# Sixteen places for tile results instead of eight, with destinations kept apart from the rows, in a two-layer graph and mixture-of-experts kernel

## The chip, the cores and the metric

The kernel runs on one core of one Trainium2 chip. The metric is the device time of one execution in microseconds (us), the median of the runs. TensorE (PE) multiplies, VectorE (DVE) and ScalarE (ACT) work on tiles in SBUF and PSUM, GpSimd (POOL) here only issues indirect DMAs (scatters by a list of row numbers), and SyncE (SP) issues nearly all other DMAs, strictly in the order of its program.

## The reference

Two layers work on x of 8 batches x 1024 nodes x 128 numbers, with one 1024 x 1024 adjacency matrix for each batch. Each layer is a graph part and then a feed-forward part with 8 experts, of which each token takes the best 2. In layer 0 the attention is computed and never used.

```python
def gnn0(x, adj):                       # layer 0
    h = x @ W_w.T + W_b
    hp = leaky_relu(adj @ h, 0.2)
    c = sigmoid(concat([x, hp]) @ gate_w.T + gate_b)
    return c * x + (1 - c) * hp
def ffn0(x):                            # hidden width 256
    xn = layernorm(x) * gamma + beta
    w = softmax(top2(xn @ Wr + br))
    return sum_e w[e] * (gelu(xn @ W1[e] + b1[e]) @ W2[e] + b2[e])
def gnn1(x, adj):                       # layer 1
    return prelu(adj @ (x @ W.T + b), alpha)
def ffn1(x):                            # hidden width 512, router on x itself
    w = top2(softmax(x @ Wr + br)); w = w / w.sum()
    xe = layernorm(x) * ln_g[e] + ln_b[e]
    return sum_e w[e] * (gelu(xe @ W1[e] + b1[e]) @ W2[e] + b2[e])
x = x + gnn0(layernorm(x), adj)
x = x + ffn0(layernorm(x))
x = x + gnn1(layernorm(x), adj)
x = x + ffn1(layernorm(x))
```

## The kernel before

Each layer has two stages, and each engine runs one program in which the order is written out by hand; semaphores alone tie the engines together.

**Graph stage** (`graph(l)` on every engine), a loop over the 8 batches. PE transposes the normalised rows, multiplies them with the weights and then with the adjacency (`aggregate`, line 722, 16 matmuls of 512 columns a batch); ACT and DVE normalise, gate and combine into `x3`, and DVE chooses the two experts of each token. `rows` and `route_2` on DVE fill `zrow` (the row, its number `tid`, its weight) and `idx` (where it goes). POOL then issues 16 indirect DMAs a batch (`send`, line 1428), which scatter the rows into `zq`, sorted by expert. The adjacency of batch b is in `adjs[(b + l) % 2]`, loaded by SP in `load_adj` (line 347). In layer 0 `hT_evac(b, 1)` comes ahead of `rows(b - 1)` on DVE (lines 1256 and 1257).

**Expert stage** (`experts(l)`), a loop over 71 tiles of 256 rows. For each tile SP loads the rows and their destinations from `zq` into a ring of 12 places `zrb` (line 429), PE transposes them (`turn`, 817 or 822), multiplies up (838 or 841), ACT applies gelu (619), PE multiplies down (855 or 860), ACT adds the bias (627), PE transposes back (870), DVE scales by the weight into a place `ye` (`y_evac`, line 1376), and POOL scatters the two halves to `yq` (`give_back`, line 1439). `y_evac` of tile i stands in DVE's turn i + 3. In layer 1 DVE also splits the hidden rows into two float16 parts (1364 and 1367). The first 32 tiles (`EARLY`) need only the rows of batches 0 to 4, and so begin before POOL has sent all batches. The results of batches 0 to 4 are complete once tile 46 is back (`CLEAR` = 47).

**Rings.** A scatter reads its destinations out of the row's own place in `zrb`, so SP may load tile i only when the scatter of tile i - 12 has landed (line 428), and `y_evac` waits for that of tile i - 8 (line 1374), as `ye` has 8 places: four in the upper quarter of `adjs[l]`, four in `dif`.

**From layer 0 to layer 1.** From turn 59 on (`NEXT_X`) DVE does five steps a turn of what layer 1 begins with (`ahead`: add the results of batches 0 and 1 to x, line 1036, statistics and norm). ACT normalises batch 0 in turn 66 (`NEXT_LN`). SP's `graph(1)` loads the results of batch 2, waits in `tiles_back` (line 372) until every tile of layer 0 is back, since four places of `ye` lie in `adjs[0]`, and only then loads the adjacency of batch 1 there. The end: SP waits for the last tile of layer 1, loads the results of batches 5 to 7, DVE adds them (lines 1417 and 1419), ACT's queue stores `out`.

Of the kernel before, what the change touches and what calls it, by code (L numbers as in the profile page):

```python
# [18 lines left out]
P = 128  # L19
D = 128  # L20
NB = 8
# [28 lines left out]
NEXT_HI, NEXT_B1, NEXT_X, NEXT_LN = 39, 51, 59, 66  # L50
XRING, BESIDE = 4, (3, 5)
WRING = 4
ZRING, YRING = 12, 8
# [34 lines left out]
def moe_gnn(nc, x, adj, params, w1_0, w2_0, w1_1, w2_1, out):  # L88
# [5 lines left out]
    with ctx:  # L94
# [33 lines left out]
        zrb = sb("zrb", [P, ZRING, HALVES, ROW])  # L128

# [44 lines left out]
        class Stage:  # L174

            def __init__(self, l):
# [5 lines left out]
                self.ye = [a.rearrange("p (s f) -> p s f", s=HALVES) for a in  # L182
                           [piece(6144 + 256 * i, 6400 + 256 * i) for i in range(4)]
                           + [alias(dif, 256 * i, 256 * i + 256) for i in range(4)]]
                self.zTe = [piece(7168 + 256 * i, 7424 + 256 * i) for i in range(2)]
                if l == 1:
                    self.zTe = [a.bitcast(f16) for a in self.zTe]
                self.yT = [piece(7680 + 256 * i, 7936 + 256 * i) for i in range(2)]
# [62 lines left out]
        zr_in, y_st = [sem(f"zr_in{i}") for i in range(ZRING)], [sem(f"y_st{i}") for i in range(ZRING)]  # L251
# [3 lines left out]
        def uses(l, i):  # L255

            return l * len(range(i % ZRING, NTILES, ZRING)) + i // ZRING + 1

        def back(l, i):

            return 32 * uses(l, i)

        def arrived(l, i):

            return 16 * uses(l, i)
# [52 lines left out]
        def _(sp):  # L318
# [17 lines left out]
            def load_x(l, b):  # L336
                load_rows(l, b)
                if l == 1:
                    load_results(b, 0)
                    load_results(b, 1)  # L340
# [9 lines left out]
            def load_first_adj(t):  # L350

                sp.dma_start(adjs[1][:, t, :], adj[t, :, :]).then_inc(LY[1].adj_in[0][t // 2], 16)
# [17 lines left out]
            def tiles_back(l, n):  # L370
                for i in range(n - ZRING, n):
                    sp.wait_ge(y_st[i % ZRING], back(l, i))
# [11 lines left out]
            def graph(l):  # L384
# [21 lines left out]
            def experts(l):  # L406
# [4 lines left out]
                for i in range(NTILES):  # L411
# [11 lines left out]
                    if i == CLEAR + ZRING:  # L423
# [3 lines left out]
                    if i >= ZRING:  # L427
                        sp.wait_ge(y_st[i % ZRING], back(l, i - ZRING))
# [7 lines left out]
                    if l == 0:  # L436
# [6 lines left out]
                        if 0 <= k < 2 * T and k % 2 == 0:  # L443
                            load_first_adj(k // 2)
# [4 lines left out]
                        if i in (CLEAR + ZRING, CLEAR + ZRING + 1):  # L449
                            load_results(0, i - CLEAR - ZRING)  # L450
# [1057 lines left out]
```

## Time and profile before

| what | us |
|---|---|
| median of 3 runs (lowest, highest) | 875.86 (874.41, 876.17) |
| time of the profiled execution | 876.54 |
| its span, first to last instruction | 874.4 |
| POOL busy | 562.4 (64%) |
| PE busy | 723.2 (83%) |

The profile is one execution. Its span is the time from the first to the last instruction; the execution's own time is 2.1 us longer. POOL's busy time leaves out the 0.30 us between two indirect DMAs, so a POOL that never waits shows about three quarters busy.

### The profile page before, as it was taken

What the parts mean: (1) busy time and instruction counts of PE and PEld (TensorE: products, weight loads), DVE (VectorE), ACT (ScalarE), POOL (GpSimd) and SP (SyncE); (2) the same over time, 40 slices, a digit from 0 to 9 for tenths busy, and PEclk for the clock granted to TensorE, in tenths of its full rate; (3) what the DMA queues carried; (4) which work ended last, traced back from release to release, by engine and by line L of the source; (5) the groups of instructions that cost most, each with busy time, mean ns of one, the idle gap of its engine ahead of it and who ended that gap; (6) DMA issues with size and microseconds to landing.
All of it is one profiled execution on the core that took longest, in us unless ns stands there. A gap on an engine that the chain in (4) does not pass through costs nothing.

```text
span 874.4 us, 16136 instructions
## 1 busy us (share of the span) xinstructions
PE 723.2 (83%) x4348; PEld 527.1 (60%) x4348; DVE 626.1 (72%) x2207; ACT 511.2 (58%) x1168; POOL 562.4 (64%) x544
## 2 busy tenths in 40 slices
PE   4899888892958899897899998973959999999950
PEld 3545444451746778786555544532858999999940
DVE  5477777688824446366578899888947888888875
ACT  2255555426736778677624445635747888888830
POOL 0007666667777777777504677777777877777870
PEclk9999999995879999999999999995989999999985
DMA  9549777624125577884397998752114454537627
GB/s 367 226 160 377 289 284 262 259 85 133 50 71 156 157 214 212 258 252 152 114 410 282 365 355 316 268 148 78 45 59 119 132 161 135 168 114 217 194 95 294
DMA packets 97669, 175.61 MB, mean 201 GB/s; under 512 B 14064, under 2 KB 60144, under 8 KB 97584
## 3 DMA queue, kind: packets, MB, share of 16 engines
q1 hardware_dynamic: 79152, 134.71, 46.3%
q0 software_dynamic: 17280, 35.69, 11.6%
q10 hardware_dynamic: 1152, 4.19, 1.2%
q8 instruction: 40, 0.66, 0.3%
q14 instruction: 45, 0.37, 0.1%
HBM read 122.30 MB, written 52.23 MB: 200 GB/s over the span
## 4 chain that ended last, share of the span: by engine, by line
PE 43%; POOL 23%; DVE 10%; issue 10%; DMA 7%; ACT 6%; SPq 0%; POOLq 0%; DVEq 0%; ACTq 0%
POOL zq L1428 15%; PE bank L722 11%; PE bank L841 9%; PE bank L860 9%; POOL yq L1439 8%; PE bank L706 3%; ACT dif L533 2%; ACT n L483 2%; PE bank L870 2%; DMA yq<-dif,zrb 2%; DMA zrb<-zq 2%; PE bank L838 2%; PE bank L691 2%; PE bank L822 2%; PE bank L855 1%
## 5 line engine op out<-in xcount | busy, mean ns | idle before, releaser
L1428 POOL DMA_INDIRECT zq<-zrow,idx x256 | 259.2, 1012 | 205.2 <-DVE idx L1136 126.8
L722 PE MATMUL bank<-adj,h 128*128 128x512 f32 x512 | 240.9, 611 | 1.1 <-DVE h L1069 1.1
L1439 POOL DMA_INDIRECT yq<-adj,zrb x144 | 152.6, 1060 | 43.9 <-issue 39.6
L1439 POOL DMA_INDIRECT yq<-dif,zrb x140 | 150.4, 1074 | 42.7 <-issue 40.2
L722 PEld LDWEIGHTS bank<-adj,h 128*128 128x128 f32 x512 | 94.7, 197 | 91.9 <-issue 90.3
L619 ACT ACTIVATE adj<-bank,b1tab 128x256 f32<-128x256 f32 x284 | 111.6, 475 | 5.9 <-PE bank L841 3.9
L841 PE MATMUL bank<-adj,wmem 128*128 128x256 f16 x852 | 108.4, 279 | 1.2 <-ACT adj L639 1.2
L860 PE MATMUL bank<-adj,wmem 128*128 128x256 f16 x852 | 105.7, 274 | 0.0
L627 ACT ACTIVATE adj<-bank,params 128x256 f32<-128x256 f32 x142 | 67.3, 474 | 56.3 <-PE bank L860 41.6
L1367 DVE TENSOR_TENSOR adj<-adj 128x512 f16<-128x512 f32 x142 | 91.4, 685 | 0.0
L619 ACT ACTIVATE adj<-bank,params 128x256 f32<-128x256 f32 x142 | 59.5, 470 | 51.8 <-PE bank L838 51.2
L860 PEld LDWEIGHTS bank<-adj,wmem 128*128 x852 | 83.8, 98 | 9.6
L841 PEld LDWEIGHTS bank<-adj,wmem 128*128 x852 | 82.2, 100 | 11.1 <-issue 1.5
L838 PE MATMUL bank<-adj 128*128 128x256 f32 x284 | 77.2, 396 | 6.9 <-DVE adj L1357 6.9
L1357 DVE TENSOR_SCALAR adj<-bank,params 128x256 f32<-128x256 f32 x71 | 38.5, 542 | 55.3 <-PE bank L817 55.3
L1376 DVE TENSOR_SCALAR adj<-bank,zrb 128x128 f32<-128x128 f32 x144 | 43.8, 346 | 46.4 <-PE bank L870 45.8
L855 PE MATMUL bank<-adj 128*128 128x256 f32 x284 | 73.6, 382 | 0.0
L1376 DVE TENSOR_SCALAR dif<-bank,zrb 128x128 f32<-128x128 f32 x140 | 42.6, 346 | 38.0 <-PE bank L870 37.5
L870 PE MATMUL bank<-params,adj 128*128 128x128 f32 x284 | 55.3, 277 | 5.0 <-ACT adj L627 2.6
L1364 DVE CAST adj<-adj 128x512 f16<-128x512 f32 x142 | 56.7, 430 | 2.3 <-ACT adj L619 2.2
L838 PEld LDWEIGHTS bank<-adj 128*128 128x128 f32 x284 | 50.5, 198 | 12.9 <-DVE adj L1357 8.6
L483 ACT ACTIVATE n<-xin,ln_m,ln_r 128x128 f32<-128x128 f32 x128 | 50.9, 482 | 9.7 <-DVE std L970 6.5
(213 smaller groups left out, 1076.4 us busy)
## 6 DMA issues: line engine op xcount, KB each, us to landing
adj<-in_adj_dram SPq DMA_DIRECT2D x60, 1024.0 KB, 10.3
zrb<-zq SPq DMA_DIRECT2D x142, 130.0 KB, 3.1
yin<-yq SPq DMA_DIRECT2D x18, 512.0 KB
xs<-x SPq DMA_DIRECT2D x16, 512.0 KB, 7.7
xin<-xs SPq DMA_DIRECT2D x12, 512.0 KB
adj<-yq SPq DMA_DIRECT2D x10, 512.0 KB, 5.0
xin<-in_x_dram SPq DMA_DIRECT2D x8, 512.0 KB, 8.1
zq<-zrow,idx POOLq DMA_INDIRECT x256, 3.6
```

Of the source, the lines that this page charges most:

```text
L483: ins = act.activation(dst[:, t, :], src[:, t, :], ACT.Identity, bias=ln_m[:, i, t:t + 1], scale=ln_r[:, i, t:t + 1])
L619: ins = act.activation(stage[l].h32[k if l else i % 4][:, 256 * c:256 * c + 256], hid_ps[k][c // 2][:, 256 * (c % 2):256 * (c % 2) + 256], ...
L722: ins = pe.matmul(acc[hf][:, :], h[j][:, t, 0:D], adjs[(b + l) % 2][:, t, 512 * hf:512 * hf + 512], start=(t == 0), stop=(t == T - 1))
L838: ins = pe.matmul(o, stage[0].w[i % WRING][:, c * P:c * P + P], zTe[k], start=True, stop=True)
L841: ins = pe.matmul(o, w1q[:, ds(e, 1), w, c * P:c * P + P], zTe[k][:, 256 * v:256 * v + 256], start=(n == 0), stop=(n == 2))
L855: ins = pe.matmul(yT_ps[:, 0:TILE], stage[0].w[i % WRING][:, HID[0] + c * P:HID[0] + c * P + P], stage[0].h32[i % 4][:, 256 * c:256 * c + ...
L860: ins = pe.matmul(yT_ps[:, 0:TILE], w2q[:, ds(e, 1), w, c * P:c * P + P], h16[i % 4][:, v, 256 * c:256 * c + 256], start=(c == 0 and n == ...
L870: ins = pe.transpose(y_ps[:, s * P:s * P + P], yT[i % 2][:, s * P:s * P + P], ident)
L1367: tt_(o[:, 1, 512 * hf:512 * hf + 512], src[:, 512 * hf:512 * hf + 512], o[:, 0, 512 * hf:512 * hf + 512], ALU.subtract).then_inc(y.h16, 1)
L1376: ins = V.tensor_scalar(buf.ye[i % YRING][:, s, :], y_ps[:, s * P:s * P + P], zr[i % ZRING][:, s, D + 1:D + 2], None, ALU.mult)
L1428: pool.indirect_dma_start(out=zq[l], out_offset=bass.IndirectOffsetOnAxis(ap=idx[b % 2][:, t, k:k + 1], axis=0), in_=zrow[b % 2][:, t, k, ...
L1439: pool.indirect_dma_start(out=yq[l], out_offset=bass.IndirectOffsetOnAxis(ap=zr[i % ZRING][:, s, D:D + 1].bitcast(u32), axis=0), in_=stage ...
```

## The change

The places `ye` become 16 (`YRING`), in `dif`, in a new buffer `yeb` and in `x3` (layer 0) or in a piece of `adjs[1]` and `n1T` (layer 1); no place is left in `adjs[0]`. `y_evac` first copies the two destinations of each row into a new ring `dest`, so a row's place, of which there are now 8 (`ZRING`), is free as soon as `y_evac` has read it, not when the scatter has landed. In layer 0 `zTe` and `yT` move to the lower half of `adjs[0]`. SP loads the last three eighths of batch 1's adjacency beside tiles 68 to 70, and the other five after the last tile has been transposed back, with no wait for the scatters. The results of batches 0 and 1 are loaded after all 71 row loads; those of batch 5 and later wait for all tiles. DVE's `ahead` starts at turn 66 with 12 steps a turn, ACT's part at turn 69. In layer 1, `combine` of batches 0 and 1 waits for the tiles whose results lie in `x3`. In layer 0 `rows` comes ahead of `hT_evac(b, 1)`.

```diff
+LASTS_AT, ADJ_FREE = CLEAR + 12, 5
-NEXT_HI, NEXT_B1, NEXT_X, NEXT_LN = 39, 51, 59, 66
-XRING, BESIDE = 4, (3, 5)
+NEXT_HI, NEXT_B1, NEXT_X, NEXT_LN = 39, 51, 66, 69
+XRING, BESIDE = 4, (3, 12)
-ZRING, YRING = 12, 8
+ZRING, YRING = 8, 16
...
-                self.ye = [a.rearrange("p (s f) -> p s f", s=HALVES) for a in
-                           [piece(6144 + 256 * i, 6400 + 256 * i) for i in range(4)]
-                           + [alias(dif, 256 * i, 256 * i + 256) for i in range(4)]]
-                self.zTe = [piece(7168 + 256 * i, 7424 + 256 * i) for i in range(2)]
+                in_x3 = [alias(a, 0, 1024) for a in x3] if l == 0 else [piece(6144, 7168), n1T[:, :]]
+                in_dif = quarters(alias(dif, 0, 1024))
+                self.ye = in_dif[:3] + quarters(yeb[:, :]) + quarters(in_x3[0]) + quarters(in_x3[1]) + in_dif[3:]
+                at = 7168 if l else 4096
+                self.zTe = [piece(at + 256 * i, at + 256 * i + 256) for i in range(2)]
...
             def load_x(l, b):
                 load_rows(l, b)
                 if l == 1:
+                    if b == EARLY_B:
+                        tiles_back(0, NTILES)
                     load_results(b, 0)
                     load_results(b, 1)
...
-                else:
-                    load_results(2, 0)
-                    load_results(2, 1)
-                    tiles_back(0, NTILES)
-                load_adj(l, 1)
+                    load_adj(0, 1)
...
-                    if i == CLEAR + ZRING:
+                    if l == 1 and i == LASTS_AT:
                         tiles_back(l, CLEAR)
                     if i >= ZRING:
-                        sp.wait_ge(y_st[i % ZRING], back(l, i - ZRING))
+                        sp.wait_ge(y.y_done, i - ZRING + 1)
                     sp.dma_start(zr[i % ZRING], zq[l][ds(row[i % 8], TILE), :].rearrange("(s p) f -> p s f", p=P))\
...
-                        if i in (CLEAR + ZRING, CLEAR + ZRING + 1):
-                            load_results(0, i - CLEAR - ZRING)
-                        if i in (NEXT_X + 6, NEXT_X + 7):
-                            load_results(1, i - NEXT_X - 6)
+                        if ADJ_FREE <= i - NTILES + T:
+                            load_eighth(1, i - NTILES + T)
...
+                if l == 0:
+                    tiles_back(0, CLEAR)
+                    for b in range(2):
+                        load_results(b, 0)
+                        load_results(b, 1)
+                    sp.wait_ge(y.y_ps, NTILES)
+                    for t in range(ADJ_FREE):
+                        load_eighth(1, t)
+                    load_results(2, 0)
+                    load_results(2, 1)
...
                         if b >= 2:
                             dve.wait_ge(y.x3_stored[j], 16 * (b // 2))
+                        elif l == 1:
+                            for i in range(7 + 4 * b, 11 + 4 * b):
+                                dve.wait_ge(y_st[i], back(0, NTILES - YRING + (i - NTILES) % YRING))
...
+                    if l == 0:
+                        write(rows(b - 1))
                     hT_evac(b, 1)
-                    write(rows(b - 1))
+                    if l == 1:
+                        write(rows(b - 1))
...
                     if i >= YRING:
-                        dve.wait_ge(y_st[(i - YRING) % ZRING], back(l, i - YRING))
+                        dve.wait_ge(y_st[i % YRING], back(l, i - YRING))
+                    if l == 0 and i in (7, 11):
+                        dve.wait_ge(y.x3_stored[i // 11], 16 * (NB // 2))
+                    V.tensor_copy(dest[:, i % YRING, :], zr[i % ZRING][:, :, D].bitcast(u32))
...
-                            out_offset=bass.IndirectOffsetOnAxis(ap=zr[i % ZRING][:, s, D:D + 1].bitcast(u32), axis=0),
-                            in_=stage[l].ye[i % YRING][:, s, :], in_offset=None).then_inc(y_st[i % ZRING], 16)
+                            out_offset=bass.IndirectOffsetOnAxis(ap=dest[:, i % YRING, s:s + 1], axis=0),
+                            in_=stage[l].ye[i % YRING][:, s, :], in_offset=None).then_inc(y_st[i % YRING], 16)
```

## Rows read from the trace of the kernel before

**Rows 1.** The page: shares of the chain that ended last, by engine.
```profile
PE 43%; POOL 23%; DVE 10%; issue 10%; DMA 7%; ACT 6%; SPq 0%; POOLq 0%; DVEq 0%; ACTq 0%
```
**Rows 2.** Timeline of POOL: start, duration, instruction, [idle before it and releaser].
```profile
186.97 0.96 POOL L1428 DMA_INDIRECT zq<-zrow,idx  x1 [4.78 <-DVE idx L1136]
...
249.43 0.95 POOL L1439 DMA_INDIRECT yq<-adj,zrb  x1 [0.30 <-issue]
...
428.91 1.25 POOL L1439 DMA_INDIRECT yq<-dif,zrb  x1 [0.30 <-issue]
469.51 0.95 POOL L1428 DMA_INDIRECT zq<-zrow,idx  x1 [39.35 <-DVE idx L1136]
...
493.26 0.95 POOL L1428 DMA_INDIRECT zq<-zrow,idx  x1 [2.54 <-DVE idx L1136]
...
646.19 0.95 POOL L1439 DMA_INDIRECT yq<-adj,zrb  x1 [0.30 <-issue]
```
**Rows 3.** Timeline of POOL, its last instruction.
```profile
853.42 0.96 POOL L1439 DMA_INDIRECT yq<-dif,zrb  x1 [0.30 <-issue]
```
**Rows 4.** Timeline of DVE, the expert stages and their ends.
```profile
241.63 0.61 DVE L1376 TENSOR_SCALAR dif<-bank,zrb 128x128 f32<-128x128 f32 x2 [0.54 <-PE bank L870]
...
243.80 0.61 DVE L1376 TENSOR_SCALAR dif<-bank,zrb 128x128 f32<-128x128 f32 x2 [0.54 <-PE bank L870]
256.12 0.54 DVE L1357 TENSOR_SCALAR adj<-bank,params 128x256 f32<-128x256 f32 x1 [11.71 <-PE bank L817]
...
395.52 0.17 DVE L966 SCALAR_TENSOR_TENSOR ln_r<-ln_t,ln_r 128x8 f32<-128x8 f32 x1
...
420.02 0.61 DVE L1376 TENSOR_SCALAR dif<-bank,zrb 128x128 f32<-128x128 f32 x2 [1.35 <-PE bank L870]
422.97 0.61 DVE L1376 TENSOR_SCALAR dif<-bank,zrb 128x128 f32<-128x128 f32 x2 [2.34 <-PE bank L870]
...
433.64 2.48 DVE L1036 TENSOR_TENSOR xin<-xin,yin 128x1024 f32<-128x1024 f32 x2
436.15 1.65 DVE L1038 BATCH_NORM_STATS2 st<-xin 128x6 f32<-128x128 f32 x8
...
655.64 0.61 DVE L1376 TENSOR_SCALAR adj<-bank,zrb 128x128 f32<-128x128 f32 x2 [11.25 <-PE bank L870]
```
**Rows 5.** Timeline of PE: the second aggregation of layer 1.
```profile
446.49 3.90 PE L722 MATMUL bank<-adj,h 128*128 128x512 f32 x5
```
**Rows 6.** Landing times (min/median/max) of give-backs, row loads and adjacency loads.
```profile
DMA to landing us min/median/max: 2.2/3.0/5.6
...
DMA to landing us min/median/max: 2.1/3.1/4.9
...
DMA to landing us min/median/max: 5.0/10.3/19.0
```
**Rows 7.** Timeline of ACT: tiles with a weight conversion beside them, then a normalisation.
```profile
332.53 0.84 ACT L619 ACTIVATE adj<-bank,params 128x256 f32<-128x256 f32 x2 [0.40 <-PE bank L838]
...
335.54 0.84 ACT L619 ACTIVATE adj<-bank,params 128x256 f32<-128x256 f32 x2 [0.49 <-issue]
...
404.65 3.17 ACT L483 ACTIVATE n<-xin,ln_m,ln_r 128x128 f32<-128x128 f32 x8
```
**Rows 8.** The chain that ended last, one piece: start, us, what.
```profile
392.15 4.07 DMA yin<-yq
```
**Rows 9.** Windows: us, busy (count) of PE, PEld, DVE, ACT, POOL, clock, DMA.
```profile
657.00:836.00 179.00, 179.00 (x1751) 162.67 (x1750) 147.02 (x349) 145.33 (x349) 142.43 (x121) 1.00 0.52 152
```
**Rows 10.** Groups between 700 and 800 us: count | busy us, mean ns | idle before.
```profile
L1439 POOL DMA_INDIRECT yq<-dif,zrb x33 | 39.2, 1187 | 10.1 <-issue 9.4 <-DVE adj L1376 0.3 <-DVE dif L1376 0.3
```
**Rows 11.** Timeline of POOL and of DVE at the same moment, a small strided copy.
```profile
202.29 0.96 POOL L1428 DMA_INDIRECT zq<-zrow,idx  x1 [0.30 <-issue]
...
202.53 0.17 DVE L1125 COPY zrow<-rt_w 128x8 f32<-128x8 f32 x1
```
**Rows 12.** Timeline of DVE: the large copy inside `rows` in layer 0.
```profile
134.51 0.69 DVE L1197 COPY zrow<-zrow 128x1024 f32<-128x1024 f32 x1
```

More of the change, by code:

```diff
@@ L128, in moe_gnn @@
         zrb = sb("zrb", [P, ZRING, HALVES, ROW])
+        dest = sb("dest", [P, YRING, HALVES], u32)
+        yeb = sb("yeb", [P, 1024])
         xin = [sb(f"xin{i}", [P, T, D]) for i in range(XRING)]
@@ L181, in __init__ @@
                             for i in range(4)]
-                self.ye = [a.rearrange("p (s f) -> p s f", s=HALVES) for a in
-                           [piece(6144 + 256 * i, 6400 + 256 * i) for i in range(4)]
-                           + [alias(dif, 256 * i, 256 * i + 256) for i in range(4)]]
-                self.zTe = [piece(7168 + 256 * i, 7424 + 256 * i) for i in range(2)]
+                quarters = lambda a: [a[:, 256 * i:256 * i + 256].rearrange("p (s f) -> p s f", s=HALVES) for i in range(4)]
+                in_x3 = [alias(a, 0, 1024) for a in x3] if l == 0 else [piece(6144, 7168), n1T[:, :]]
[3 more added lines that the diff above has]
+                self.zTe = [piece(at + 256 * i, at + 256 * i + 256) for i in range(2)]
                 if l == 1:
                     self.zTe = [a.bitcast(f16) for a in self.zTe]
-                self.yT = [piece(7680 + 256 * i, 7936 + 256 * i) for i in range(2)]
+                self.yT = [piece(at + 512 + 256 * i, at + 768 + 256 * i) for i in range(2)]
                 self.w = [piece(2048 + 2 * HID[0] * i, 2048 + 2 * HID[0] * (i + 1)) for i in range(WRING)]
@@ L249, in moe_gnn, with uses @@
         LY = [Layer(0), Layer(1)]
-        zr_in, y_st = [sem(f"zr_in{i}") for i in range(ZRING)], [sem(f"y_st{i}") for i in range(ZRING)]
+        zr_in, y_st = [sem(f"zr_in{i}") for i in range(ZRING)], [sem(f"y_st{i}") for i in range(YRING)]
         f_x, f_y = sem("f_x"), [sem(f"f_y{i}") for i in range(len(ylast))]
         f_sum, f_out = sem("f_sum"), sem("f_out")
-        def uses(l, i):
-            return l * len(range(i % ZRING, NTILES, ZRING)) + i // ZRING + 1
+        def uses(l, i, ring):
+            return l * len(range(i % ring, NTILES, ring)) + i // ring + 1
         def back(l, i):
-            return 32 * uses(l, i)
+            return 32 * uses(l, i, YRING)
         def arrived(l, i):
-            return 16 * uses(l, i)
+            return 16 * uses(l, i, ZRING)
         def sent(b):
@@ L348, in load_adj, with load_eighth @@
                                  adj[b * T + 2 * c:b * T + 2 * c + 2, :, :].rearrange("t p i -> p t i")).then_inc(y.adj_in[j][c], 16)
-            def load_first_adj(t):
-                sp.dma_start(adjs[1][:, t, :], adj[t, :, :]).then_inc(LY[1].adj_in[0][t // 2], 16)
+            def load_eighth(b, t):
+                sp.dma_start(adjs[1 - b][:, t, :], adj[b * T + t, :, :]).then_inc(LY[1].adj_in[b][t // 2], 16)
             def load_weights():
@@ L370, in tiles_back @@
             def tiles_back(l, n):
-                for i in range(n - ZRING, n):
-                    sp.wait_ge(y_st[i % ZRING], back(l, i))
+                for i in range(n - YRING, n):
+                    sp.wait_ge(y_st[i % YRING], back(l, i))
             def load_last(b, part):
@@ L443, in experts @@
                         if 0 <= k < 2 * T and k % 2 == 0:
-                            load_first_adj(k // 2)
+                            load_eighth(0, k // 2)
                         if k == 1:
@@ L459, in experts @@
                             sp.dma_start(xlast[b], xs_v[1][b * P:(b + 1) * P, :, :]).then_inc(f_x, 16)
-                        k = i - CLEAR - ZRING
+                        k = i - LASTS_AT
                         if 0 <= k < 2 * EARLY_B:
                             load_last(*divmod(k, 2))
+                if l == 0:
[8 more added lines that the diff above has]
+                    load_results(2, 1)
             for l in range(2):
@@ L720, in aggregate @@
                     if t % 2 == 0 and hf == 0:
-                        pe.wait_ge(y.adj_in[j][t // 2], 16 * (b // 2) + (32 if l == 1 and j == 0 else 16))
+                        pe.wait_ge(y.adj_in[j][t // 2], 16 * (b // 2) + (32 if l == 1 else 16))
                     ins = pe.matmul(acc[hf][:, :], h[j][:, t, 0:D], adjs[(b + l) % 2][:, t, 512 * hf:512 * hf + 512],
```

## The prediction, made before the changed kernel ran

> **What bounds the kernel now.** The page first: PE has 43% of the chain that ended last and POOL 23% [rows 1], so neither is the bound throughout, and one goes stage by stage. Then POOL's timeline, where the brackets are to be looked at [rows 2]. POOL waits 4.78 us for DVE ahead of batch 5's sends, at 186.97; from there to its last give-back of layer 0 at 428.91 no bracket names a wait of more than a fraction of a microsecond for another engine. So POOL leaves layer 0 at 430.2, whatever PE does. Then it idles 39.35 us, since layer 1's first rows must first be made, waits 2.54 us ahead of batch 1 at 493.26, and from there is never without work until its last instruction at 853.42 [rows 3]. Behind that come only the last loads, sums and stores, which the change leaves alone.
>
> So two things set the time: when layer 1's graph stage begins, and how long POOL's work from 493.26 on takes. The first hangs on the end of layer 0's expert stage, for which I read DVE's timeline [rows 4]. Left alone, a tile takes 243.80 - 241.63 = 2.17 us; after eight tiles DVE waits 11.71 us, as no scatter is back; the last `y_evac` ends at 423.6. POOL gives back 71 tiles in (428.91 - 249.43) / 141 = 1.273 us an instruction, 2.55 us a tile [rows 2]. Tiles of 2.17 us are thus held to POOL's pace by the rings, and only the depth of the rings says how far PE may be ahead at the end.
>
> **The rings in layer 0.** `y_evac` of tile i now waits for tile i - 16, and a row's place for no scatter. Tile 7 ends at 244.4 [rows 4]; tiles 8 to 15 follow at 2.17 us. Tile 16 would be evacuated near 262.6, and tile 0 is back at 249.43 + 1.27 + 3.0 = 253.7 (landing, [rows 6]), so nothing stops there. Up to tile 63 there are 56 tiles, 8 of them with a weight conversion or bias that makes them 335.54 - 332.53 = 3.01 us [rows 7]: 244.4 + 56 x 2.17 + 8 x 0.84 = 372.6. The ring allows tile 63 at 249.43 + 95 x 1.273 (the second half of tile 47) + 3.0 = 373.4. I take 373.5.
>
> **The handover.** From DVE's turn 66, in which tile 63 is evacuated, the new order costs time. SP issues the last row load once tile 62 is evacuated, near 371, then an eighth of the adjacency, then batch 0's results, which land 4.1 us after issue [rows 8], about 377. DVE stands until then, 3.5 us. Two additions are 2.48 us, the statistics 1.65, two norm steps of 0.2 each [rows 4]: 381.4. Turn 67: 1.1 us for its tile (two instructions of 0.6 and 0.5), eleven norm steps 2.2, and the wait for batch 1's results, issued behind the additions at 379.5 and there about 385; one addition 1.24. Turns 68 and 69: 2.3 us for the tiles, the second addition 1.24, statistics 1.65, thirteen norm steps 2.6, and about 2 us for ACT, which spends 3.17 on normalising batch 0 [rows 7] in its turn 69: near 395.5. Then the last four tiles, held by PE and ACT at 1.35 + 0.61 = 1.96 us each, as they are now [rows 4]: last `y_evac` about 402 instead of 423.6. **Term: -21.6 us.**
>
> **Does layer 1 stay that much earlier?** Batch 1's adjacency: three eighths are there by then, five go out at 401, and even with the 10.3 us median of such loads [rows 6] they land by 414; PE wants them at 446.49 - 21.6 = 424.9 [rows 5]. Batch 2's results stand behind those five on SP and land near 411 to 413; DVE wants them at 433.64 - 21.6 = 412.0 [rows 4]: 0 to 1.5 us late, where now they are early. I take +0.5. The tiles in `x3` (55 to 62) are back by 249.43 + 125 x 1.273 + 3.0 = 411.6 and wanted after 420. POOL still gives back until 430.2 and has batch 0's sends at 469.51 - 21.6 = 447.9: its idle time shrinks from 39.35 to 18 us and stays idle. All tiles of layer 0 are back at 433; batch 5's results, which wait for that, are asked for after 445. So the shift reaches 493.26 and every send behind it.
>
> **Layer 1's rings.** DVE waits 11.25 us for tile 8, until 655.64 [rows 4], and PE is then busy 179.00 of 179.00 us [rows 9]. Sixteen places take that stall away, and PE would end 10.7 us earlier. But POOL, never idle, can't. What changes for it is its neighbour: an indirect DMA takes 0.95 us at 646.19, where DVE stands, and beside layer 0's tiles, but 1187 ns beside layer 1's [rows 2, 10]. With the stall gone some seven cheap ones become dear (7 x 0.237 = +1.7); with PE and DVE ending further ahead, some 13 at the end become cheap (-3.1). **Term: -1.4 us.** Bounds: POOL falls into step with PE's tile of 179.00 / (1751 / 30 matmuls) = 3.07 us, where it now averages (853.42 - 646.19) / 141 x 2 = 2.94: 62 x 3.07 + 8 x 2.52 - 70 x 2.94 = +4.7; or all of PE's stall is won, -10.7.
>
> **The added copies.** 142 small copies on DVE, which is 147.02 / 179.00 = 82% busy in layer 1's tiles [rows 9] and less in layer 0's: hidden, at 0.17 us each. What they do to POOL: a small strided copy at 202.53 leaves the send that began at 202.29 at 0.96 us [rows 11]. That is the nearest row, so 0; the bound is 1187 - 950 = 237 ns each.
>
> The Trainium skill (SBUF — State Buffer, "Who interferes with whom") says that POOL writes its DMA descriptors through a port that a VectorE instruction in a two-port mode locks for its whole length, a copy of 32-bit numbers within SBUF among them. The 1187 against 950 ns agree with it, the small copy of rows 11 doesn't; by the rule every added copy would lock POOL out, which is rival (d).
>
> **The hT order.** `rows`, with a copy of 0.69 us [rows 12] and 0.9 in all, now stands ahead of hT. DVE's sum is the same; PE's product from hT comes 0.9 us later and is wanted behind `route_2`, 1.5 us of small steps later; it just fits. I take +0.3 in POOL's start at 186.97, bounds -1 and +1.5.
>
> **Row places 12 to 8.** A load is issued when tile i - 8 is evacuated, four tiles or 8.7 us ahead of its use, and lands in 3.1, at most 4.9 [rows 6]: nothing.
>
> **Sum** against the profiled execution's 876.54: -21.6 + 0.5 - 1.4 + 0.3 = 854.3; the median of the runs is 0.7 below that execution, so 853.7.
>
> **The rivals.**
> (a) The handover costs more. Two loads of results stand one behind the other in DVE's path. If each needs 10.3 us, as the adjacency loads do [rows 6], instead of 4.1, the last tile is 12.4 us later: 866. For it: eighths of the adjacency go out right ahead. Against: 4.07 us beside such traffic [rows 8].
> (b) The stall in layer 1 is won in full: 853.7 - 9.3 = 844.4. For: PE is busy throughout behind it. Against: POOL has no idle time.
> (c) The change doesn't do what it says: layer 1 begins, but its second batch waits as long as now, since its adjacency stands on SP behind two batches of results and the last transpose. The gain would be the 1.4 us of the rings: 874. It needs the eighths to land at 446 instead of 414. Against: 10 us to spare.
> (d) Slower: each destination copy holds POOL up as the float16 steps do. POOL sets the pace for about 47 copies of layer 0 and 71 of layer 1; 118 x 0.237 = 28 us, so 881.7. It decides from 22.2 / 118 = 0.19 us a copy. For: POOL never idles there. Against: rows 11.
>
> **Numbers.** Forecast, 849 to 860 around 854: 0.60. (a), 860 to 869: 0.20. (b), 842 to 849: 0.12. (c), 869 to 875: 0.03. (d): 0.05. The range to hold 8 in 10 is 845 to 867. A difference under 0.2% can't be told from none here; faster 0.94, same 0.01, slower 0.05.
>
> **What would show it.** Last `y_evac` of layer 0 near 402, with POOL's last give-back still at 429. PE's second aggregation of layer 1 near 425 with no wait for `adj`. POOL idle 18 us between the layers. DVE's waits of 11.71 and 11.25 us gone, yet POOL's stretch from batch 1's first send to its last instruction still about 359 us (853.42 - 493.26 = 360.2 now). The forecast falls if that stretch changes by over 5 us, if DVE waits over 8 us at a time for `yin`, or if POOL's instructions beside layer 0's tiles rise above 0.96 us.

## The result, and the profile after

The changed kernel takes 855.07 us (median of 4 runs, 854.05 to 855.82), beside 875.13 us (4 runs) for the kernel before: a ratio of 0.977 [0.9745, 0.9794]. Forecast were 854.0 and 845 to 867. The profiled execution took 855.62 us, 20.9 less than the one of before. Later the same changed kernel ran again (e12 below) and took 850.8 us, so the times of kernels that were not measured beside each other are not to be compared within 4 us; below, each ratio is against the kernel before measured beside it.

The page of the changed kernel, its span and the shares of the chain that ended last [rows 1]:

```profile
span 853.4 us, 16280 instructions
PE 47%; DVE 21%; POOL 12%; ACT 9%; issue 7%; DMA 4%; POOLq 0%; SPq 0%; ACTq 0%; DVEq 0%
```

POOL's timeline of the changed kernel, the lines that answer to [rows 2] and [rows 3]: batch 5's first send in layer 0, the first and the last give-back of layer 0, the first sends of layer 1's batches 0 and 1, the last instruction.

```profile
179.80 0.96 POOL L1448 DMA_INDIRECT zq<-zrow,idx  x1 [3.14 <-DVE idx L1147]
...
242.91 0.96 POOL L1459 DMA_INDIRECT yq<-dif,dest  x1 [0.31 <-issue]
...
424.57 0.96 POOL L1459 DMA_INDIRECT yq<-yeb,dest  x1 [0.30 <-issue]
449.81 0.96 POOL L1448 DMA_INDIRECT zq<-zrow,idx  x1 [24.27 <-DVE idx L1147]
...
473.57 0.95 POOL L1448 DMA_INDIRECT zq<-zrow,idx  x1 [2.54 <-DVE idx L1147]
...
834.45 0.96 POOL L1459 DMA_INDIRECT yq<-yeb,dest  x1 [0.31 <-issue]
```

Set against the lines of before, they divide the gain. Batch 1's first send came 493.26 - 473.57 = 19.7 us earlier. POOL's stretch from there to its last instruction is 834.45 - 473.57 = 360.9 us, where it was 360.2: -0.7. Behind it 853.4 - 834.45 = 19.0 us are left, where they were 874.4 - 853.4 = 21.0: +2.0. Together 21.0 us. The first line shows what the sum did not hold: already at batch 5 of layer 0, before the first expert tile, POOL is 186.97 - 179.80 = 7.2 us earlier, and its wait for DVE is 3.14 instead of 4.78 us.

Not all of these 7.2 us come from the change. POOL's very first send, in the kernel before, in the changed kernel and in a second profile of the changed kernel (e12):

```profile
65.35 1.20 POOL L1428 DMA_INDIRECT zq<-zrow,idx  x1 [64.90 <-DVE idx L1136]
```

```profile
64.48 1.21 POOL L1448 DMA_INDIRECT zq<-zrow,idx  x1 [64.03 <-DVE idx L1147]
```

```profile
61.94 1.21 POOL L1448 DMA_INDIRECT zq<-zrow,idx  x1 [61.49 <-DVE idx L1147]
```

The two profiles of one kernel differ by 2.5 us there. Counted from its own first send, batch 5 comes after 121.6 us in the kernel before and after 115.3 in the changed one, so 6.3 us are the change and 0.9 are the start. Places in different profiles are therefore also compared below as counted from the profile's own first send.

DVE's timeline of the changed kernel at the handover, which answers to [rows 4] and [rows 8]: tile 63's `y_evac`, the additions of batch 0's results, the last tile, the additions of batch 2's results.

```profile
368.61 0.60 DVE L1396 TENSOR_SCALAR dif<-bank,zrb 128x128 f32<-128x128 f32 x2
...
376.17 2.48 DVE L1047 TENSOR_TENSOR xin<-xin,yin 128x1024 f32<-128x1024 f32 x2 [6.96 <-DMA yin<-yq]
...
403.37 0.17 DVE L1394 COPY dest<-zrb 128x2 uint32<-128x2 uint32 x1 [4.17 <-PE bank L881]
403.45 0.60 DVE L1396 TENSOR_SCALAR yeb<-bank,zrb 128x128 f32<-128x128 f32 x2
...
417.02 2.48 DVE L1047 TENSOR_TENSOR xin<-xin,yin 128x1024 f32<-128x1024 f32 x2 [3.11 <-DMA yin<-yq]
```

Tile 63 ends at 369.2 and the last tile at 404.1: 34.9 us where the prediction had 373.5, 402 and so 28.5. DVE waits 6.96 us for batch 0's results, twice the 3.5 of the sum, and 4.17 us for the last tile, whose product back stands on PE behind eight transposes of layer 1's batch 0. SP's queue shows when it asked for those results, and PE's timeline what the wait did to PE:

```profile
368.17 11.30 SPq L338 DMA_DIRECT2D yin<-yq  x4
```

```profile
381.42 2.07 PE L849 MATMUL bank<-adj 128*128 128x256 f32 x4 [10.57 <-DVE adj L1374]
```

From issue to DVE's start are 376.17 - 368.17 = 8.0 us, where one such load took 4.07 [rows 8]; here four loads of 512 KB stand in one row. PE stands 10.57 us meanwhile, and the four matmuls behind that take 2.07 us, where the same four take 1.03 us at 368.04; from 381 to 385 us the granted clock is 0.50.

### The profile page after: what moved, and what is told of

Read it like the earlier page. It is cut to its first block, busy times and chain, and to the rows that moved or that the text cites. A ratio compares the mean times of both kernels' runs of the same rounds, so it can differ in the third digit from the quotient of the medians.

```text
span 853.4 us, 16280 instructions
## 1 busy us (share of the span) xinstructions
PE 711.3 (83%) x4348; PEld 524.7 (61%) x4348; DVE 635.2 (74%) x2349; ACT 512.1 (60%) x1168; POOL 566.9 (66%) x544
## 3 DMA queue, kind: packets, MB, share of 16 engines
q10 hardware_dynamic: 1152, 4.19, 1.2%
## 4 chain that ended last, share of the span: by engine, by line
PE 47%; DVE 21%; POOL 12%; ACT 9%; issue 7%; DMA 4%; POOLq 0%; SPq 0%; ACTq 0%; DVEq 0%
PE bank L733 13%; POOL yq L1459 12%; PE bank L852 7%; PE bank L871 7%; PE bank L866 5%; PE bank L849 5%; PE bank L717 3%; PE bank L881 2%; ACT n L494 2%; ACT dif L544 2%; ACT z L494 2%; PE bank L702 2%; PE bank L746 1%; DVE st L1049 1%; PE bank L828 1%
## 5 line engine op out<-in xcount | busy, mean ns | idle before, releaser
L733 PE MATMUL bank<-adj,h 128*128 128x512 f32 x512 | 234.8, 598 | 1.1 <-DVE h L1080 1.1
L733 PEld LDWEIGHTS bank<-adj,h 128*128 128x128 f32 x512 | 92.8, 192 | 90.1 <-issue 88.5
L1459 POOL DMA_INDIRECT yq<-yeb,dest x80 | 86.8, 1086 | 24.4 <-issue 24.1
L1459 POOL DMA_INDIRECT yq<-dif,dest x76 | 79.3, 1043 | 23.2 <-issue 21.0
L1394 DVE COPY dest<-zrb 128x2 uint32<-128x2 uint32 x142 | 32.8, 231 | 81.7 <-PE bank L881 71.6
L1459 POOL DMA_INDIRECT yq<-x,dest x64 | 64.2, 1003 | 19.5 <-issue 17.4
L1381 DVE CAST adj<-adj 128x512 f16<-128x512 f32 x142 | 54.9, 424 | 1.9 <-ACT adj L630 1.2
```

Source lines behind the costliest of these rows:

```text
L733: ins = pe.matmul(acc[hf][:, :], h[j][:, t, 0:D], adjs[(b + l) % 2][:, t, 512 * hf:512 * hf + 512], start=(t == 0), stop=(t == T - 1))
L1459: pool.indirect_dma_start(out=yq[l], out_offset=bass.IndirectOffsetOnAxis(ap=dest[:, i % YRING, s:s + 1], axis=0), in_=stage[l].ye[i % YRI ...
```

## The experiments

Each kernel is the one before or the changed one with the edit shown. All times are medians; the kernel before, measured beside them, took 874.82 us (e1, e2, e3 and e6), 874.62 (e4, e5, e7 and e8) and 874.34 (e9 to e12).

**e1: the order of hT alone, in the kernel before.**

```diff
+                    if l == 0:
+                        write(rows(b - 1))
                     hT_evac(b, 1)
-                    write(rows(b - 1))
+                    if l == 1:
+                        write(rows(b - 1))
```

> The kernel before with one change: in layer 0 rows stands ahead of hT_evac(b, 1). Theory A (clock): with hT later by 1 us, PE waits less than the 2.72 us it waits now for the normalised rows, the granted clock of batches 1 to 5 stays at 1.00 instead of 0.91 to 0.93, a batch takes 22.3 instead of 23.9 us, POOL starts batch 5 near 180 instead of 187, and as POOL bounds the rest of layer 0 and layer 1 follows it, the time falls by 6 to 8 us (868). Theory B (my prediction): the order is worth -1 to +1.5 us; the 7 us seen in the changed kernel come from something else of it.

868.82 us, ratio 0.993 [0.9904, 0.9956]: this edit, which the sum had at +0.3, takes 6 us off by itself. Its batches follow each other at 22.3 us, where those of before follow at 23.9. PE's timeline tells why. First the kernel before, batch 2 of layer 0; the columns are start, duration, instruction, count and idle time ahead:

```profile
120.91 0.66 PE L691 MATMUL bank<-params,n 128*128 128x128 f32 x4 [2.72 <-ACT n L483]
121.41 3.04 PE L722 MATMUL bank<-adj,h 128*128 128x512 f32 x4
```

The same place in the changed kernel; in e1 the wait is 1.82 us:

```profile
118.47 0.66 PE L702 MATMUL bank<-params,n 128*128 128x128 f32 x4 [1.81 <-ACT n L494]
118.97 1.88 PE L733 MATMUL bank<-adj,h 128*128 128x512 f32 x4
```

The product from hT comes a little later, so PE's wait for the normalised rows that follows it is 1.8 instead of 2.7 us long. The four matmuls behind it take 1.88 instead of 3.04 us: they are not other matmuls, they run at another clock. (A new wait of 1.1 to 1.2 us for hT comes ahead of PE's product from it, so not all that the clock gives back is kept.) The windows view from 100 to 170 us says the same of the whole stretch; the last column is from POOL's sends:

| kernel | PE busy, instructions | granted clock | batch to batch |
|---|---|---|---|
| before | 61.14 us, 242 | 0.94 | 23.9 us |
| changed | 60.80, 260 | 1.00 | 22.3 |
| e1 (before, rows first) | 60.88, 260 | 1.00 | 22.3 |
| e2 (changed, hT first) | 61.09, 238 | 0.93 | 23.8 |

PE is busy for as long in all four, but gets 260 instead of some 240 instructions done. From POOL's first send to batch 5's are 115.2 us in e1, 6.4 less than in the kernel before: four batches at 1.6 us.

**e2: the changed kernel with the old order of hT**, the same edit taken back.

> The changed kernel with the old order back: hT_evac(b, 1) ahead of rows in layer 0. Theory A (clock): batches 23.9 us again at clock 0.92, POOL's batch 5 at 187, the time 5 to 7 us above the changed kernel's 855, so 860 to 862. Theory B: 854 to 856.

857.66 us, 0.9805 [0.9774, 0.9837]. POOL's and DVE's timelines:

```profile
184.95 0.95 POOL L1445 DMA_INDIRECT zq<-zrow,idx  x1 [4.79 <-DVE idx L1147]
...
452.81 0.96 POOL L1445 DMA_INDIRECT zq<-zrow,idx  x1 [22.20 <-DVE idx L1147]
```

```profile
372.22 0.60 DVE L1393 TENSOR_SCALAR dif<-bank,zrb 128x128 f32<-128x128 f32 x2
```

The time lies between the two that were expected (860 to 862 by the clock, 854 to 856 without it). But for its +0.3 this is the kernel that the sum described. Tile 63 ends at 372.8, forecast 373.5; the last tile ends at 405.5, so the handover is 32.7 us long, forecast 28.5. Counted from the first send (63.65 here), the order is worth 6.0 us at batch 5, and 3.8 us at layer 1's first send against the changed kernel's first profile, 6.2 against e12; of the time it is 0.65% against e12 and 0.36% against the changed kernel's first runs: 3 to 6 us, at most what it is worth alone.

**e3: the clock by itself.** In the kernel before, four more products (eight instructions in the trace), whose results nobody uses, fill PE's wait for the normalised rows, which now stands behind them and behind PE's wait for `t1_done`, and the order of DVE stays the old one.

```diff
-                pe.wait_ge(y.norm[0], n + 1)
                 if n + hf >= 1:
                     pe.wait_ge(y.t1_done, 2 * n + hf)
+                if l == 0 and n >= 2 and hf == 0:
+                    for _ in range(4):
+                        pe.matmul(trb[0][:, :], ident, par[:, 0:512], start=True, stop=True)
+                pe.wait_ge(y.norm[0], n + 1)
```

> The kernel before, old order kept, but in layer 0 from batch 2 on PE does 4 extra matmuls of 512 columns (their result is overwritten) while it waits for the normalised rows, so that its idle time of 2.72 us there falls to about 1 us. Theory A (clock): the clock stays at 1.00 and batches take 22.3 to 22.5 us; POOL's batch 5 near 180, the time 6 to 8 us lower than before, with no change on DVE at all. Theory C (the order shortens DVE's own path): nothing gained, 875, or up to 2 us slower from the extra work.

PE's filler and two of POOL's batches:

```profile
143.90 3.60 PE L691 MATMUL bank<-params 128*128 128x512 f32 x8
```

```profile
139.82 0.95 POOL L1431 DMA_INDIRECT zq<-zrow,idx  x1 [1.81 <-DVE idx L1139]
162.52 0.96 POOL L1431 DMA_INDIRECT zq<-zrow,idx  x1 [1.82 <-DVE idx L1139]
```

The filler is longer (3.60 us) than the wait that it fills (2.72), and the first ones, at 52.28 us, stand where PE had no such wait; so it costs where it begins: batch 2's first send is at 117.13, where before has 113.95, and 2.9 of these 3.2 us are there at the first send of all, 68.26. Yet the batches then follow at 22.7 us, not 23.9, and the granted clock of the window is 1.00. PE has more work and the batch is shorter, with DVE's order as it was: that is the clock, and DVE's path, the rival, is out. Batch 5 comes at 186.6, as before, and so the 6 to 8 us that were expected off the time didn't come: 873.73 us, 0.9984 [0.9957, 1.0011].

The Trainium skill (TensorE: Matmul & The Clock Gate, "HAM oscillation — how this bites in real kernels") describes a matmul kernel in which each tile's wait for a DMA lets the gate throttle PE again, so that every next tile starts at half the clock, and advises bringing the matmuls together. The trace agrees in kind: each batch's wait of 2.72 us was followed by slow matmuls in the kernel before, and the one of 1.81 us was not.

**e5 and e6: how deep the rings are, layer by layer.** `y_evac` of tile i waits for tile i - 8 as before, all else is as in the changed kernel; e5 in layer 0, e6 in layer 1.

```diff
+                    if l == 0 and i >= 8:
+                        dve.wait_ge(y_st[(i - 8) % YRING], back(l, i - 8))
```

> The changed kernel, with y_evac in layer 0 alone waiting for the scatter of tile i - 8. If the gain of the ring comes as predicted (POOL never gains, PE ends up to eight tiles of 2.55 us further ahead of it), the last y_evac of layer 0 goes from 404 to about 420 and the time to 869 to 873. If the handover (first additions of layer 1, their loads) decides and not the lag, it rises by under 5 us.

e5: 871.96 us, 0.9969 [0.9947, 0.9991], against 0.974 to 0.977 of the changed kernel. POOL's first send of layer 1:

```profile
467.23 0.96 POOL L1450 DMA_INDIRECT zq<-zrow,idx  x1 [42.51 <-DVE idx L1147]
```

So layer 0's rings carry the change: 17 to 20 us of time, 18 us in the last tile (422.2 to 404.1), as expected. Batch 5's first send was at 178.7 in e5, so the order's gain was there, but at layer 1's first send it is gone: e5 has it 403.9 us after its first send of all, before 404.2, and e1, which has the order alone, 399.3. Some 3 us of this are POOL's pace: its give-backs of layer 0 follow at 1.293 us in e5 and at 1.272 in e1, 142 of them. Why is open; one copy more on DVE doesn't cost that much (e4).

> The changed kernel, with y_evac in layer 1 waiting for the scatter of tile i - 8 as before (16 places in layer 0 alone). Theory of the prediction (POOL bounds layer 1): DVE's wait of some 11 us near tile 8 comes back, yet the time is within 2 us of the changed kernel's 855. Rival (b) of the prediction: 864 to 866.

e6: 850.23 us, 0.9715 [0.9683, 0.9746], below the 853 to 857 that were expected; DVE's wait near tile 8, expected at some 11 us, is 2.25. Giving layer 1 only eight places makes nothing slower; POOL's stretch from batch 1's first send to its last instruction is 356.3 us instead of 360.9. Where layer 1's tiles begin, POOL in the changed kernel and then in e6:

```profile
627.96 1.24 POOL L1459 DMA_INDIRECT yq<-dif,dest  x1 [0.30 <-issue]
629.50 1.22 POOL L1459 DMA_INDIRECT yq<-dif,dest  x1 [0.30 <-issue]
631.02 1.24 POOL L1459 DMA_INDIRECT yq<-dif,dest  x1 [0.30 <-issue]
```

```profile
626.80 0.95 POOL L1461 DMA_INDIRECT yq<-dif,dest  x1 [0.30 <-issue]
628.06 1.35 POOL L1461 DMA_INDIRECT yq<-dif,dest  x1 [0.30 <-issue]
629.72 0.96 POOL L1461 DMA_INDIRECT yq<-dif,dest  x1 [0.31 <-issue]
630.98 1.35 POOL L1461 DMA_INDIRECT yq<-yeb,dest  x1 [0.30 <-issue]
```

With sixteen places the give-backs are dear from the start, 1.22 and 1.24 in turn, and two of them with their gaps take 631.02 - 627.96 = 3.06 us, PE's tile to the hundredth: POOL is in step with the tiles, so that each of its instructions meets the same piece of DVE's turn. With eight, 0.95 and 1.35 alternate here, 2.92 us a tile. Nothing in either trace makes POOL wait. But this is how the layer begins, not how it goes on. Later, e6 is in step too:

```profile
720.60 1.21 POOL L1461 DMA_INDIRECT yq<-dif,dest  x1 [0.30 <-issue]
722.12 1.23 POOL L1461 DMA_INDIRECT yq<-dif,dest  x1 [0.30 <-issue]
723.65 1.22 POOL L1461 DMA_INDIRECT yq<-dif,dest  x1 [0.30 <-issue]
```

Counted from the first give-back of layer 1, the 41st comes after 60.9 us in the changed kernel and after 56.5 in e6; the 81st after 122.1 and 117.7; the last after 210.7 and 206.2. So the whole difference, 4.4 us, arises in the first 40, about 20 tiles, while DVE in e6 waits for scatters (2.25 us at 626.60) and POOL's instructions are shorter (a mean of 1.07 us in the first 24, against 1.21). From there to the 81st both follow at 3.06 us a tile.

The stretch in all profiles with sixteen places but e4's: 360.9, 360.2 (e12), 360.5 (e2), 359.6 (e5), 359.3 (e7), 360.1 (e8, e9). With eight: 356.3 (e6), 356.1 (e10), and with the rings of before 356.4 (e1), 353.6 (e3) and 360.2 in the one profile of before. Of those 360.2, 152.9 lie ahead of layer 1's first give-back, where all the others but e4 have 149.6 to 150.9; its give-backs take 207.2, as e6's do (206.2). So that profile is at the upper end, and not through its give-backs.

**e4: the copies.** Each tile's destinations are copied four times instead of once, in both layers.

```diff
+        more = sb("more", [P, YRING, 3, HALVES], u32)
...
+                    for k in range(3):
+                        V.tensor_copy(more[:, i % YRING, k, :], zr[i % ZRING][:, :, D].bitcast(u32))
```

> The changed kernel with every copy of destinations made four times (three of them into a spare buffer that nobody reads), 426 more small copies on DVE. POOL's give-backs in layer 0 went from 970 to 984 ns with the change. If a small copy holds POOL up (rival (d), in small: 14 ns a give-back), three more make it some 42 ns more in layer 0, 1026 ns, and 142 x 0.042 = 6 us there; the time 861 or more. If the 14 ns come from something else, the mean stays within 990 ns and the time within 2 us of the changed kernel's 855.

910.29 us, 1.0421 [1.0372, 1.0469]: 55 to 60 us over the changed kernel, which neither expectation had (861 or more by a price a copy, 855 without one). In layer 0 a give-back took 984 ns in the changed kernel and 992 with three copies more, so a copy costs POOL 3 ns there, and the 14 ns between before (970) and the changed kernel are not the copy's. In layer 1 it took 1188 and then 1493. POOL's and DVE's timelines of e4:

```profile
723.05 2.59 POOL L1462 DMA_INDIRECT yq<-yeb,dest  x1 [0.30 <-issue]
725.95 0.96 POOL L1462 DMA_INDIRECT yq<-adj,dest  x1 [0.30 <-issue]
```

```profile
722.12 0.30 DVE L1397 COPY more<-zrb 128x2 uint32<-128x2 uint32 x3
722.34 0.60 DVE L1399 TENSOR_SCALAR yeb<-bank,zrb 128x128 f32<-128x128 f32 x2
722.86 0.75 DVE L1382 CAST adj<-adj 128x512 f16<-128x512 f32 x2
723.52 1.28 DVE L1385 TENSOR_TENSOR adj<-adj 128x512 f16<-128x512 f32 x2
727.00 0.17 DVE L1395 COPY dest<-zrb 128x2 uint32<-128x2 uint32 x1 [2.20 <-DMA yq<-yeb,dest]
```

DVE runs without a break from 722.1 to 724.8. The scatter that POOL began at 723.05 ends at 725.6, 0.8 us after DVE has stopped, and the one at 725.95, with DVE standing, takes 0.96. So this give-back isn't lengthened by so much for each neighbour: it looks as if nearly all of it was done once DVE stood, and the copies had closed the pause of 0.3 to 0.5 us that DVE has in each tile of the changed kernel. Then POOL is the bound of the whole stage and the rings fill: DVE's 2.20 us are a wait for a scatter. The Trainium skill (SBUF — State Buffer, "Who interferes with whom") says that VectorE in its two-port modes and GpSimd contend for a shared pair of ports, and that the one that issues first holds it for its whole instruction, the other standing still. The 2.59 against 0.96 us agree in kind, but the hold here spans several instructions, none of them over 0.7 us; which of them hold POOL was not tried one by one.

**e7, e8, e9: the handover.** e7: the last three eighths of batch 1's adjacency are asked for with the other five, behind the results. e8: layer 1's first steps on DVE two turns later. e9: batch 2's results ahead of those eighths.

```diff
-                        if ADJ_FREE <= i - NTILES + T:
-                            load_eighth(1, i - NTILES + T)
...
-                    for t in range(ADJ_FREE):
+                    for t in range(T):
```

> The changed kernel, with the three eighths of the adjacency that go out beside tiles 68 to 70 moved behind the last transpose, to the other five. Theory: DVE's wait of 7.0 us for batch 0's results (8 us from issue to landing instead of the 4.1 I reckoned) comes from the eighths right ahead of them in the queue; then the wait falls to about 3.5 us, the last y_evac comes 3 us earlier, but batch 2's results, now behind eight eighths, come 3 to 4 us later than the 3.1 us they are late: the time 854 to 857. If the wait stays at 7 us, the eighths are not the cause.

e7: 854.45 us, 0.9762 [0.9728, 0.9797]. Its DVE, and its first send of layer 1:

```profile
367.93 1.22 DVE L1045 TENSOR_TENSOR xin<-xin,yin 128x1024 f32<-128x1024 f32 x1 [4.29 <-DMA yin<-yq]
...
395.07 0.60 DVE L1394 TENSOR_SCALAR yeb<-bank,zrb 128x128 f32<-128x128 f32 x2
...
413.29 1.23 DVE L1045 TENSOR_TENSOR xin<-xin,yin 128x1024 f32<-128x1024 f32 x1 [7.54 <-DMA yin<-yq]
```

```profile
451.01 0.96 POOL L1446 DMA_INDIRECT zq<-zrow,idx  x1 [28.08 <-DVE idx L1145]
```

With the eighths gone, batch 0's results come sooner (wait 4.29 instead of 6.96, 5.4 us after issue instead of 8.0), and the last tile ends at 395.7, which is 333.6 us after the first send of all, 4 to 6 less than in the two profiles of the changed kernel (339.6 and 337.6). But batch 2's results, now behind eight eighths, come late (7.54), and layer 1's first send is at 451.0, 388.9 us after the first of all, where the changed kernel has 385.3 and 383.0: more than the gain is given back at once. That the eighths ahead of these loads lengthen them is shown; moving them only moves the wait.

```diff
-NEXT_HI, NEXT_B1, NEXT_X, NEXT_LN = 39, 51, 66, 69
-XRING, BESIDE = 4, (3, 12)
+NEXT_HI, NEXT_B1, NEXT_X, NEXT_LN = 39, 51, 68, 69
+XRING, BESIDE = 4, (3, 23)
```

> The changed kernel, with DVE's first work of layer 1 begun at turn 68 instead of 66, 23 steps a turn instead of 12: tiles 64 and 65 are evacuated while the results of batch 0 are on their way. Theory (the loads' landing stands in DVE's path, then the last tiles behind it): the 7.0 us wait falls to 1 to 3 us and the last y_evac comes at 397 to 400 instead of 404; the time 849 to 852. If the path is the sum of DVE's own steps and not the wait, nothing is gained: 854 to 857.

e8: 852.02 us, 0.9737 [0.9701, 0.9774]; last tile 400.5, first send of layer 1 446.9 (336.5 and 383.0 us after the first of all). DVE:

```profile
374.25 0.17 DVE L1394 COPY dest<-zrb 128x2 uint32<-128x2 uint32 x1 [3.40 <-DMA yq<-dif,dest]
```

The wait for results is gone; in its place DVE waits 3.40 us for a scatter, since with two more tiles ahead of it the ring of sixteen is full. Its ratio is that of e12 (0.974): nothing that can be told.

```diff
+                    load_results(2, 0)
+                    load_results(2, 1)
                     sp.wait_ge(y.y_ps, NTILES)
                     for t in range(ADJ_FREE):
                         load_eighth(1, t)
-                    load_results(2, 0)
-                    load_results(2, 1)
```

> The changed kernel, with SP loading the results of batch 2 ahead of its wait for the last transpose and of the five eighths. DVE's wait of 3.1 us for them at 417 goes to nothing. If that wait is on the path of layer 1's start, batch 0's sends begin 2 to 3 us earlier and the time falls by as much against the changed kernel beside it; if PE's first aggregation sets the pace there (hT of the second half is wanted only when its 16 matmuls are done), under 1 us.

e9: 851.48 us, 0.9737 [0.97, 0.9775]. The wait of 3.11 us for batch 2's results is gone from DVE, but from the last tile to the first send are 448.5 - 401.6 = 46.9 us, where the changed kernel has 45.7 and, in e12, 45.4. That wait lay beside other work; the +0.5 of the sum for it was nothing.

**e10, e11, e12: the parts together**, on one chip. e10 takes e6, e8 and e9 at once; e11 the same with a lag of five tiles in layer 1; e12 is the changed kernel untouched.

> The changed kernel with three edits together: first work of layer 1 from turn 68 with 23 steps, results of batch 2 ahead of the eighths, and in layer 1 y_evac waiting for tile i - 8. If their causes are separate (landing in DVE's path, DVE and POOL in step in layer 1), the gains of 3, 1 and 4.5 us add up: 845 to 848. If POOL takes back what the earlier start gives, 850.

> The same, with y_evac in layer 1 waiting for tile i - 5. Theory (POOL is slow when DVE runs on without gaps for it, and fast when DVE has to wait for POOL): POOL's mean give-back in layer 1 falls further below 1156 ns, and the time is 0 to 4 us lower than with i - 8. Rival: PE, held by POOL more often, now ends last, and it is 0 to 5 us slower.

> The changed kernel as it is, on the same chip, for comparison: 853 to 857, whichever theory holds.

| kernel | us | ratio to before | first send of all | last tile of layer 0 | batch 1's first send, layer 1 | POOL's stretch |
|---|---|---|---|---|---|---|
| e12 | 850.84 | 0.974 [0.9709, 0.9772] | 61.9 | 399.5 | 468.7 | 360.2 |
| e10 | 846.60 | 0.969 [0.9658, 0.9722] | 64.2 | 401.1 | 469.8 | 356.1 |
| e11 | 851.25 | 0.9743 [0.9712, 0.9774] | 65.2 | 400.8 | 468.8 | 358.0 |

POOL's first send of batch 1 and its last instruction in e10 (in e12 they are at 468.71 and 828.90):

```profile
469.84 0.95 POOL L1450 DMA_INDIRECT zq<-zrow,idx  x1 [2.54 <-DVE idx L1147]
...
825.96 0.96 POOL L1461 DMA_INDIRECT yq<-yeb,dest  x1 [0.30 <-issue]
```

e10 is 4.2 us below the changed kernel. In the traces its stretch is 4.1 us shorter. Its batch 1 comes 1.1 us later by the clock of the profile, but 1.1 us sooner as counted from the first send of all, which is within what two profiles of the changed kernel differ by. So the gain is layer 1's eight places, and of the handover's two edits none can be told. The intervals of the two ratios overlap, but none of e10's six runs (844.99 to 849.95) is as slow as the fastest of e12's (849.97), and e6 points the same way. With five tiles of lag the gain is gone: DVE waits for scatters (9.8 us at 621.9), POOL's mean give-back of layer 1 is 1172 ns and not below the 1156 of e10, the stretch is 358.0, and the tiles are held, so that 22.6 us are left behind POOL's last instruction and not 19.1. e10 is the fastest kernel of this study.

The two profiles of the changed kernel have the last tile at 404.1 and 399.5, but 2.5 us of this are there at the first send of all; 339.6 and 337.6 us behind it, they lie 2.1 apart.

## Why the prediction came out right

The total did, and in part by luck: the order of hT gave 6 us that the sum did not have, the handover cost 6 that it did not have either, and the two errors have opposite signs.

- **Rings of layer 0.** Right, mechanism and size: without them (e5) the last tile is at 422.2. With the old order of hT (e2) tile 63 ends at 372.8, 0.7 us from the forecast. In the changed kernel the working holds from its own rows: first give-back 242.91, pace (424.57 - 242.91) / 141 = 1.288, so 242.91 + 95 x 1.288 + 3.0 = 368.3, and 369.2 was measured.
- **Handover.** The term was mis-sized: 28.5 us in the sum, 34.9 in the changed kernel, 32.7 and 33.7 in e2 and e12. The step that failed is "batch 0's results, which land 4.1 us after issue": with four such loads in a row behind eighths of the adjacency it was 8.0, and 5.4 without the eighths (e7). 1.3 us are a slip in the adding: four tiles of 1.96 us from 395.5 on end at 403.3, not at 402. The rest is PE, which stands 10.57 us meanwhile and starts again at the low clock, and which has layer 1's first transposes ahead of the last tile; DVE waits 4.17 us for that tile. The three direct attempts (e7 to e9) moved the waits and won nothing that can be told. Rival (a) had the right mechanism, at 4 to 6 us instead of 12.
- **hT order.** The step that failed most. It was priced as 0.9 us of DVE's work against PE's next need, +0.3, with a bound of -1. Measured: -6.3 at batch 5, -6 in the time by itself (e1). The trace of before had it: a wait of PE in each batch with slow matmuls behind it, and a granted clock of 0.91 and 0.92 from 100 to 150 us, in a stretch in which [rows 2] shows POOL waiting for DVE. The sum made no use of that clock.
- **Copies.** About nothing, as forecast: 3 ns a copy in layer 0 (e4). POOL's give-backs there do take 984 instead of 970 ns, 2.0 us over the layer, for a reason that is open. In layer 1 they take 1157 with eight places and the copies (e6), 1152 without the copies (e1). Rival (d) is out for one copy; e4 shows that its condition was put wrongly, as a price a copy, when it is a pause that must be left.
- **Rings of layer 1.** Wrong in sign: -1.4 forecast, and the stretch with sixteen places is 3.9 to 4.8 us longer than with eight (changed kernel and e12 against e6 and e10). The step that failed is the seven cheap give-backs that become dear, +1.7: the loss comes at the layer's start, as that step has it, but is 4.4 us, and 3.0 against the trace of before (57.9 us to the 41st give-back). The gain of 3.1 at the end was 1.8 (73.3 us from the 91st give-back to the last instead of 75.1). The upper bound had POOL in step with a tile of 3.07 us as what the change might bring; it is so in the middle of the layer whatever the depth. The wait of 11.25 us [rows 4] did go (from 641 to 663 DVE's waits are 0.33 to 0.51 us), and the bound was POOL: rival (b) is out. Another wait came, 4.5 us at 773.7, where SP stands in `tiles_back`, and made POOL no later, as it still had tiles to give back.
- **The shift reaches all sends behind it.** Right: 19.7 us at batch 0 and at batch 1, of which 0.9 are the start of the profile. Rival (c) is out; PE's second aggregation began at 428.4, where the forecast had 425, 18.1 us earlier than [rows 5].
- **The end.** Not in the sum: 19.0 us behind POOL's last instruction instead of 21.0. The last `y_evac` now begins 16.2 us ahead of POOL's last instruction, where it was 8.9, and DVE is done with the sums of the early batches before the last scatter. In both kernels DVE then waits for the last loads (4.84 us at 861.91 in before), but now they land sooner, with a median of 5.6 us from issue instead of 6.5, with no store beside them until DVE has used the first:

```profile
841.86 1.22 DVE L1437 TENSOR_TENSOR n<-n,zrow 128x1024 f32<-128x1024 f32 x1 [11.08 <-DMA zrow<-yq]
```

That this is the reason for the 2 us was argued from the traces and not tried. The others bear it out: with 5.4 to 8.9 us between the last `y_evac` and POOL's last instruction (e3, e1, e11, before) 24.1 to 21.0 us are left behind, with 16.2 or more (all the rest) 18.7 to 19.7. It isn't the depth of layer 1's rings, as e6 and e10 have 16.2 as well.

By places, not terms: at layer 1's batch 1 the sum had -21.6 + 0.5 + 0.3 = -20.8, and the trace -19.7. Of that -21.6 were the rings and the handover as worked out, -6.3 the clock, -0.9 the start of the profile, and some 9 were lost again ahead of the last tile (6.4 in the handover, about 3 ahead of tile 63). Layer 1's stretch was 0.7 longer instead of 1.4 shorter, and the end gave 2.0: -21.0, where the sum had -22.2.

## What to carry to other kernels

When a change shifts one engine's small step by a microsecond, read the granted clock of the stretch and the wait of TensorE that it lengthens or shortens, before pricing the step by its duration: here 0.9 us less idle time a batch was worth 1.6 us a batch. A deeper ring doesn't make the engine behind it faster. It lets the engines ahead of it finish earlier, and pays where something hangs on them: in layer 0 POOL still gave back until 424.6 us, but layer 1 could begin some 20 us sooner. In layer 1 nothing of that kind followed, and the depth only took away the waits beside which POOL's instructions were cheap: 4 us lost, while every such wait in the profile disappears. Two profiles are to be laid side by side from a common early event, as one kernel's can differ by 2.5 us before the part in question begins. A load's landing time is to be taken from rows with as much ahead of it in its queue.

## What the runs showed of the hardware

- TensorE: a wait of 2.72 us in each batch of 23.9 was followed by a granted clock of 0.94 over the stretch and by four matmuls in 3.04 us; waits of 1.81 us, or the same wait filled with idle products, by 1.00 and 1.88 us.
- GpSimd's indirect DMA: 0.95 us with VectorE standing, 1.22 and 1.24 in step with layer 1's tiles at either depth of the ring, 2.59 beside a VectorE without a pause. A copy of 128 x 2 numbers costs it 3 ns where VectorE has pauses left, and three more of them a tile cost the kernel 55 to 60 us, nearly all of it in layer 1, where they leave it none.
- Loads of 512 KB: 4.07 us in the chain of before [rows 8]; with four in a row, 5.4 from issue to use, and 8.0 behind adjacency loads.
